# Eleven warm-up products instead of seventeen ahead of the first transposes, and the channel key products split around the first half of down projection 6

## The diff under test

Of the four groups of warm-up products in front of the transposes, nine, five, two and one become eight, one, one and one. The two behind the transposes stay. `down` takes the tiles to do as an argument. In the turn of expert 6, chunks 0 and 1 of the channel key products come first, then tiles 0 and 1 of down projection 6, then chunks 2 and 3, then tiles 2 and 3. Nothing else is different; the other engines' instructions are the same in the same order.

```diff
-            def down(e):
+            def down(e, tiles=range(NT)):
                 pe.wait_ge(w2_in[e], 16)
...
-                for n in range(NT):
+                for n in tiles:
                     dst = LAST[n] if e == EXP - 1 else tile(Y[e % 2], n)
...
             pe.wait_ge(warm_ready, 1)
-            keep_busy(9)
+            keep_busy(8)
             pe.wait_ge(const_ready, 8)
             pe.wait_ge(x_own_in, 16)
-            keep_busy(5)
+            keep_busy(1)
             pe.wait_ge(own_stats, 1)
-            keep_busy(2)
+            keep_busy(1)
             pe.wait_ge(rstd_own, 1)
             keep_busy(1)
...
-                if e == 6:
+                if e != 6:
+                    down(e)
+                else:
                     gate_in()
-                    channel_in(range(HC))
-                down(e)
-                if e == 6:
+                    channel_in((0, 1))
+                    down(e, (0, 1))
+                    channel_in((2, 3))
+                    down(e, (2, 3))
                     channel_out()
```

## The program it belongs to

```python
xn = _layernorm(x, axis=-1)
x = x + attn_ref(xn, ...) + ffn_ref(xn, ...)

# attn_ref, channel mixing at its end
xk = h * f_tmk + hx * (1.0 - f_tmk)
xr = h * f_tmr + hx * (1.0 - f_tmr)
kk = jnp.square(jax.nn.relu(jnp.einsum('btc,fc->btf', xk, f_kw)))
kv = jnp.einsum('btf,cf->btc', kk, f_vw)
x = x + jax.nn.sigmoid(jnp.einsum('btc,dc->btd', xr, f_rw)) * kv

# ffn_ref, for each of the 8 experts
h = jax.nn.gelu(jnp.einsum('bsh,mh->bsm', x, W1[e]) + b1[e], approximate=False)
y = jnp.einsum('bsm,hm->bsh', h, W2[e]) + b2[e]
out = out + y * w_e[..., None]
```

## The kernel as it stood

| | |
|---|---|
| median of 2 runs | 82.84 us (82.78 to 82.91) |
| the profiled execution, whole | 82.68 us |
| its span on the slowest core | 80.8 us |
| what lies around the span | 1.88 us |
| busy share of TensorE, VectorE, ScalarE | 95%, 73%, 55% |

### One profiled run, no edit

One profiled execution on the slowest core, in us unless ns is written; L12 is line 12 of the kernel. 1 busy time (PEld: TensorE's weight loads), 2 busy tenths in 40 slices (PEclk: granted clock), 3 DMA queues, 4 the chain that ended last, 5 costly groups with the idle time before them and its releaser, 6 DMA issues.

```text
span 80.8 us, 1336 instructions; the slowest of 8 cores (80.1 to 80.8 us)
## 1 busy us (share of the span) xinstructions
PE 76.5 (95%) x482; PEld 62.6 (77%) x482; DVE 59.3 (73%) x162; ACT 44.3 (55%) x73; POOL 6.2 (8%) x25
## 2 busy tenths in 40 slices
PE   2999999989999999999999999999999999999980
PEld 1335687455998966879989988998998868999970
DVE  3069979996999929999999999683299938150840
ACT  4216994999965987990089009608924986000000
POOL 6230050000000700000000001300000000000000
PEclk9999999999999999999999999999999999999999
DMA  0899999999300000000000000000000000000022
GB/s 10 224 216 277 316 327 335 305 302 349 125 0 0 0 0 0 0 0 0 8 4 0 0 0 0 0 0 0 8 0 0 0 0 0 0 0 8 0 65 69
DMA packets 3623, 5.96 MB, mean 74 GB/s; under 512 B 536, under 2 KB 1184, under 8 KB 3616
## 3 DMA queue, kind: packets, MB, share of 16 engines
q1 hardware_dynamic: 3472, 5.84, 23.7%
q10 hardware_dynamic: 144, 0.03, 0.3%
HBM read 5.60 MB, written 0.26 MB: 73 GB/s over the span
## 4 chain that ended last, share of the span: by engine, by line
PE 91%; ACT 3%; issue 1%; DVE 1%
PE ps_y L228 33%; PE ps_h L199 8%; PE ps_h L234 8%; PE ps_h L201 7%; PE ps_h L200 7%; PE ps_a L352 4%; PE ps_a L228 2%; PE ps_a L205 2%; PE ps_a L199 1%; PE ps_a L310 1%; PE ps_h L257 1%; PE ps_a L200 1%; PE ps_a L201 1%; PE ps_a L319 1%; PE ps_a L333 1%
## 5 line engine op out<-in xcount | busy, mean ns | idle before, releaser
L387 ACT ACTIVATE g<-ps_h,small_sb 128x512 f32<-128x512 f32 x32 | 21.1, 690 | 14.5 <-PE ps_h L201 14.3
L228 PEld LDWEIGHTS ps_y<-w_sb,g 128*128 128x128 f32 x240 | 27.8, 192 | 0.9 <-issue 0.5
L228 PE MATMUL ps_y<-w_sb,g 128*128 128x128 f32 x240 | 28.2, 275 | 0.0
L199 PE MATMUL ps_h<-x_hi,w_hi 128*128 128x512 f32 x29 | 12.4, 429 | 0.3 <-ACT g L387 0.3
L201 PE MATMUL ps_h<-x_hi,w_lo 128*128 128x512 f32 x29 | 11.4, 394 | 0.0
L200 PE MATMUL ps_h<-x_lo,w_hi 128*128 128x512 f32 x29 | 11.4, 394 | 0.0
L511 DVE SCALAR_TENSOR_TENSOR acc<-ps_y,w_tok,acc 128x128 f32<-128x128 f32 x24 | 6.7, 343 | 2.6 <-PE ps_y L228 2.6
L488 DVE TENSOR_TENSOR w_lo<-w_sb,w_hi 128x512 fp32r<-128x512 f32 x7 | 4.8, 686 | 5.2 <-ACT w_hi L377 5.2
L234 PE MATMUL ps_h<-warm 128*128 128x512 bf16 x19 | 7.0, 544 | 1.5 <-DVE warm L514 1.5
L199 PEld LDWEIGHTS ps_h<-x_hi,w_hi 128*128 128x128 f32 x29 | 5.5, 189 | 2.2 <-ACT g L387 1.2
L201 PEld LDWEIGHTS ps_h<-x_hi,w_lo 128*128 128x128 f32 x29 | 5.4, 188 | 1.3
(11 more groups left out here) (174 smaller groups left out, 108.8 us busy)
## 6 DMA issues: line engine op xcount, KB each, us to landing
w_sb<-w SPq DMA_DIRECT2D x16, 256.0 KB, 7.3
mats_sb<-mats SPq DMA_DIRECT2D x1, 640.0 KB, 9.4
x_tok<-x_own SPq DMA_DIRECT2D x1, 256.0 KB, 3.7
xp_tok<-x_pre SPq DMA_DIRECT2D x1, 256.0 KB, 5.1
out<-out_sb SPq DMA_DIRECT2D x4, 64.0 KB, 1.6
kvr_sb<-kvr SPq DMA_DIRECT2D x1, 192.0 KB, 5.6
small_sb<-small ACTq DMA_DIRECT2D x1, 26.5 KB, 3.9
b_sb<-b SPq DMA_DIRECT2D x1, 4.0 KB
```

Source lines behind the costliest of these rows:

```text
L199: mm(dst, w_h, a_h, start=True, stop=False)
L228: last = mm(dst, g[:, e % G_BUFS, m, n * P:(n + 1) * P], w_sb[:, e, 1, m * P:(m + 1) * P], start=(m == 0), stop=(m == HC - 1))
L387: A_(g[:, e % G_BUFS, m, :], H[i % 3][:], ACT.Gelu, bias=vec(B1 + i)).then_inc(gelu_done, 1)
```

## Measured

Change in run time: -0.47%.

The changed kernel takes 82.54 us in the median of 43 runs (81.94 to 83.85), the kernel before 82.86 us in 42 runs. The ratio is 0.9953 with a 95% interval of 0.9937 to 0.9969: about 0.4 us faster, by 0.26 to 0.52 us. The ratio rests on fast executions alone, which leaves out one of 93.77 us of the kernel before (its others reach from 82.53 to 83.52) and three of the changed kernel, of 83.31, 83.74 and 83.85 us, each with its slowest core at a mean granted clock of 0.979: without them the mean is 0.39 us lower than before, with these three 0.32 us. The profiled execution took 82.26 us; its slowest core is core 6.

What follows compares the result with a forecast made beforehand. Landing of `x_tok` and VectorE's chain set the start, TensorE the end. Profiled 82.68 - 0.27 (stall) + 0 (warm-up) = 82.41, median 0.16 above: 82.57, rounded 82.6 us; range 82.2 to 83.3.

Steps and rivals of the forecast that it cites:

- The stall: First key product of chunk 2 waits for ScalarE's relu of chunk 0; splitting the keys removes it, minus 0.27 us.
- The 0.15 us of margin: Before line 352's weight load near the end: chunk 3's square at 70.61, load at 70.76, so no wait.
- The rival of late squares: Squares miss line 352's weight load, TensorE idles and the 0.27 us gain is given back, 82.8 us; chance 0.12.
- The warm-up, taken at 0: Six fewer warm-up products before the transposes: bounds nothing to 0.33 us gained on the slowest core, taken as 0.
- The reason given: At the start, VectorE splits weights during the transposes, so core 4's 0.73 us of delay is gone by `zp_tok`'s turn.
- Two effects that I had set down as rivals: At the start: warm-up gates slowest core, 82.2 us, chance 0.08; clock rises late, 0.21 us per product, chance 0.15.
- I take the rise as unharmed: 0 us: TensorE's clock still reaches its upper level before line 257 despite fewer warm-up products and pauses, costing 0 us.
- the range given (0 to 1.4 us): Cost of a late clock over the nine products of lines 257 to 263: none, up to 9 x 0.21 - 0.5.
- The upper end: All nine products of lines 257 to 263 at 1.2 GHz, 0.5 us of delay free: 1.4 us.
- The statement that the granted clock in the records does not show the level: In the warm-up, the step from 1.2 to 2.4 GHz shows in product spacing, 0.43 then 0.22 us, not granted clock.
- about 2.6: Predicted sign: the transposes of line 249 start about 2.6 us behind the landing on every core.
- 0.5 from the starts: Predicted sign: about 0.5 us of idle before line 267, the 0.46 us won turning into waiting for `wr_parts`.

Runs made afterwards that it cites:

- split_late: Changed kernel with three tiles of down projection 6 between key chunks 1 and 2, one behind chunk 3: 83.32 us, ratio 1.0063 to the kernel before.
- cast_early: Changed kernel with VectorE rounding the first expert's weights while waiting for ScalarE's roots: 82.01 us, ratio 0.9881 to the kernel before; again 82.04 us, 0.9871.
- keys_only: Kernel before with only the channel key products split, seventeen warm-up products kept: 82.54 us, ratio 0.9958 to the kernel before.
- warm_only: Kernel before with only the warm-up cut to eleven products, channel key products in one piece: 82.86 us, ratio 1.0003 to the kernel before.
- pause_long: Changed kernel without the three single warm-up products, eight at the start then none until the transposes: 83.89 us, ratio 1.0111 to the kernel before.

## Looking back

### Why the prediction was right, and where it was not

**The stall.** Minus 0.27 us was the sum's only term, and the profile after has it to the hundredth, with the key products alone giving the whole measured gain. The medians fell by 0.32 us, the ratio says 0.26 to 0.52; the 0.27 lies at its near edge. What makes up the 0.1 us to the middle of that interval is not shown.

**The squares.** The 0.15 us of margin is what the profile shows, and 0.9 us more of the down projection in front of the last keys turned it into a delay of 0.86. The rival of late squares did not happen; its price, the costlier start of about 0.27 us, was close to the 0.24 that split_late shows.

**The warm-up, taken at 0.** As a median this holds: 1.0003, with an interval of half a per cent from end to end. The reason given, that VectorE's chain behind the landing absorbs the transposes' delay, is shown by cast_early, by the 8.71 on all cores after, and by the bend at 3.3 us. But it is not the whole account. Two effects that I had set down as rivals both occur. Seventeen products gate early cores by up to 0.5 us (core 1 of keys_only), while in the profile after the transposes begin 2.40 to 2.44 us behind the landing on all eight. And a core now and then loses 0.4 to 0.7 us to a clock at its lower level (0.40 and 0.50 on cores 6 and 7 of warm_only, 0.74 on core 2 of split_late). The runs suggest the sum of both: the changed kernel's 43 reach from 81.94 to 83.85, keys_only's 12 only from 82.09 to 82.86. That the two cancel in the median is argued, not shown; as far as they do, the 0 for the warm-up was luck, since it was given for another reason.

**The clock.** The step that failed is "I take the rise as unharmed: 0 us". With eleven products and pauses the rise is late on some cores (core 6 of warm_only), and on others the clock was up and went down again (core 7 of warm_only, core 2 of split_late), which the prediction did not consider. It did not decide the median: such a fall is in 3 of the changed kernel's 43 executions. The price for a core with eleven products was in the range given (0 to 1.4 us), since only some of the nine products ran at the lower level in full. The upper end itself was too low: core 1 of pause_long, with all nine at that level, lost 10.38 - 8.71 = 1.67 us, as its first product behind the turn also started 4.12 behind the landing in place of 3.98, and the router's products behind the nine were slower at first. The statement that the granted clock in the records does not show the level holds for a rise from the start, as on core 1 of pause_long, but not for a fall, which the stretches above show. The Trainium skill, TensorE: Matmul & The Clock Gate, Part 1, has the array throttled by default and released by sustained activity; the runs with none, and with eight and a pause, agree (1.66 us for the three products of line 257 in place of 0.96, on all cores with none and on core 1 with the pause).

**Small readings.** The transposes start 2.41 us behind the landing, not about 2.6, as core 3 was itself held a little by its warm-up. The idle time in front of line 267 is 0.25 us by its row, where I had worked out 0.5 from the starts: a row's idle time counts from the modelled end of the product before. The 0.25 could have been read in advance: on core 3 line 257 started the same 3.98 behind the landing, and its line 267 had 0.25.

**What stays open.** Seven of the changed kernel's 43 executions are above 83 us. In three of them, the three longest, the slowest core (81.5, 82.0 and 82.1 us) has the clock of 0.979 that goes with a fall. In the other four (83.07 to 83.14) the slowest core has 1.000. A late landing can do that, and so can a late rise, which the mean does not show; the trace is of one execution of each kernel only.

### What to carry to other kernels

Subtract from each core's span the moment its first data landed: here eight cores of the changed kernel collapse onto 76.03 to 76.12, and those of the kernel before whose `x_lo` did not wait onto 76.31 to 76.40, and the chain of waits, which ran through seventeen warm-up products, would have been misread without it. Filler work has a price only beyond the slack of its next consumer, and that slack changes when another engine gets faster: the same six products were worth 0 and then 0.6 us. Where filler keeps a clock up, look at its pauses too, and not at its number alone: three small products behind the waits were worth 1.35 us here. No run moved the same number of products from one place to another, so that the place by itself matters is not shown. And read the granted clock of every core in every execution: here it shows a price of the pauses that no median shows.

### What was not expected of the hardware

TensorE's clock fell back to 1.2 GHz while products were still being issued, on a core that had idled 0.36, 0.72 and 0.43 us between single products of 0.39: granted 0.79 from 6.8 us and 0.50 from 8.2 to 10 us. A second trace, core 2 of split_late, has it with pauses of 0.72 and 0.43 us. That the pauses brought it down rests on where it occurs (12 of 87 executions with eleven products in groups of eight and three single ones, none of 87 with seventeen or more) and is not shown by a run that changes the pauses alone. Eight warm-up products followed by 1.0 to 2.0 us of idle gave 83.89 us, while none at all gave 83.47, so a warm-up that stops early bought nothing here.
